# A graph network on one core: 12 of 68 edge chunks gathered instead of counted, and PSUM operands in the third pass

## The edit

Only 56 chunks are counted. The other 12 (`GTURNS`) are handled one a turn, a turn being four counted chunks, in both passes: the split features are stored to HBM (`x3_tables`), GpSimd gathers their rows tile by tile in three blocks of eight (`GB`), VectorE makes a one-hot of the destination within a window of 112 for each block (`match_gathered`), TensorE multiplies the one-hots with the gathered rows, and the sum is added to `acc` as the others are. In the third pass the node numbers, the gate weights, the products and the unweighted one-hot (`iota_ps`, `w_gate2_ps`, `prod_ps`, `hot01_ps`) lie in PSUM; the last two overlap, so there are waits on `hot_set` and `gate_dotted`.

```diff
+GTURNS = (NCH - 1) // (SLABS + 1) - 1
+GB = CT // GT
+NCC = NCH - GTURNS
+GT0 = NCC * CT
...
+    x3_tables = [nc.dram_tensor(f"x3_table{p}", [NP, 3 * XS], BF16, kind="Internal").ap() for p in range(2)]
+    counts = nc.dram_tensor("counts", [NCC, P, NT * CW], F16, kind="Internal").ap()
...
+        GROOM = 20
+
+        def row_of(t):
+            return gathered_x[:, t, :] if t < GROOM else gathered_x_more[:, t - GROOM, :]
...
+        dst_hot = [a[:, 0:GT * WIN // 2].bitcast(F16).rearrange("p (t n) -> p t n", t=GT)
+                   for a in (stage[:, :], t0[:, :, :].rearrange("p c f -> p (c f)"),
+                             t1[:, :, :].rearrange("p c f -> p (c f)"))]
+        gathered_sum = sb("gathered_sum", [WIN, DA])
...
+        iota_ps = psum[:, 5, 0:W]
+        w_gate2_ps = psum[:, 5, W:W + D]
+        prod_ps = slots[:, 24:24 + GT, 0:D]
+        hot01_ps = psum[:, 6, 0:GT * W].rearrange("p (t w) -> p t w", t=GT)
...
+        def turn_of(i, p):
+
+            return None if isinstance(i, int) else i + (p * GTURNS - 1)
+
+        def gathered_adds(i, p, k):
+
+            turn = turn_of(i, p)
+            return (p + (i > 0)) * GTURNS + 1 if turn is None else turn + 1 + (k == GB)
...
+            def store_table(p, c0, c1):
+                sp.dma_start(x3_tables[p].rearrange("(t p) f -> p t f", p=P)[:, c0 * C:c1 * C, :],
+                             x3[:, c0 * C:c1 * C, :, :].rearrange("p t i f -> p t (i f)")).then_inc(table_stored[p], 16)
+
+            sp.wait_ge(s_meta, 1)
+            sp.wait_ge(split1.bottom, NC)
+            store_table(0, 0, NC)
...
+            def gather_x(p):
+                pool.wait_ge(table_stored[p], 16 * (NC if p else 1))
+                with pool.Fori(1, GTURNS + 1) as i:
+                    turn = turn_of(i, p)
+                    for k in range(GB):
+
+                        pool.wait_ge(gath.used, turn * GB + k + 1)
+                        pool.nop(nofuse=True)
+                        nc.gpsimd.tensor_copy(row_now[:, k * GT:(k + 1) * GT],
+                                              row_index[:, bass.ds((i - 1) * CT + k * GT, GT)]).then_inc(gath.index, 1)
+                        pool.wait_ge(gath.index, turn * GB + k + 1)
+                        pool.nop(nofuse=True)
+                        for t in range(k * GT, (k + 1) * GT):
+                            pool.indirect_dma_start(
+                                row_of(t), None, x3_tables[p],
+                                bass.IndirectOffsetOnAxis(ap=row_now[:, t:t + 1].bitcast(U32), axis=0),
+                            ).then_inc(gath.rows[k], 16)
+
+            pool.wait_ge(s_meta, 1)
+            gather_x(0)
...
+            def multiply_gathered(turn, k, width, tiles):
+                for t in tiles:
+                    if t == 0:
+                        pe.wait_ge(gath.hot, turn * GB + k + 1)
+                        pe.wait_ge(gath.rows[k], (turn + 1) * 16 * GT)
+                        if k == 0:
+                            pe.wait_ge(gath.collected, turn + 1)
+                    mm = nc.tensor.matmul(psum[0:WIN, 7, 0:3 * width], dst_hot[k][:, t, :],
+                                          row_of(k * GT + t).rearrange("p (i f) -> p i f", i=3)[:, :, 0:width],
+                                          start=(k == 0 and t == 0), stop=(k == GB - 1 and t == GT - 1),
+                                          skip_group_check=True)
+                    if t == GT - 1:
+                        mm.then_inc(gath.used, 1)
+
+            def put_gathered(ps, turn, before, width):
+
+                pe.wait_ge(gath.collected, turn + 2)
+                pe.wait_ge(gath.added, turn + 1)
+                pe.wait_ge(ps.added, before)
+                nc.tensor.matmul(placed(width), gathered_sum[:, 0:width], ident[0:WIN, 0:WIN],
...
             def count_chunk(c, k, i):
+                turn = turn_of(i, 0)
                 for q in range(CP):
+                    if turn is not None and k < GB and 1 <= q <= 4:
+                        multiply_gathered(turn, k, DA, range(2 * q - 2, 2 * q))
+                    if turn is not None and k == GB and q == 3:
+                        put_gathered(count1, turn, c, DA)
                     pe.wait_ge(evacuated, CP * c + q + 1)
...
-                multiply(c, slabs[k], 4 + k % 2, D, 0, NT, count2.multiplied)
+                turn = turn_of(i, 1)
+                multiply(c, slabs[k], 4 + k % 2, D, 0, NT // 2, count2.multiplied)
+                if turn is not None and k == GB:
+                    put_gathered(count2, turn, c + 1, D)
+                multiply(c, slabs[k], 4 + k % 2, D, NT // 2, NT, count2.multiplied)
                 if not is_first(c):
-                    put(count2, c - 1, (k - 1) % 2, D)
+                    put(count2, c - 1, (k - 1) % 2, D, gathered_adds(i, 1, k))
+                if turn is not None and k < GB:
+                    multiply_gathered(turn, k, D, range(GT))
                 if isinstance(c, int) and c == 1:
...
+            def match_gathered(turn, i, k):
+                dve.wait_ge(gath.used, turn * GB + k + 1)
+                keys = key[:, bass.ds(GT0 + (i - 1) * CT + k * GT, GT)]
+                nc.vector.tensor_tensor(dst_hot[k], iota_lo[:, 0:WIN].unsqueeze(1).to_broadcast([P, GT, WIN]),
+                                        keys.unsqueeze(2).to_broadcast([P, GT, WIN]), ALU.is_equal)\
+                    .then_inc(gath.hot, 1)
+
+            def collect_gathered(turn, width):
+                bank = psum[0:WIN, 7, :]
+                to = gathered_sum[:, 0:width]
+                dve.wait_ge(gath.used, turn * GB + 2 * GB)
+                dve.wait_ge(gath.placed, turn + 1)
+                nc.vector.tensor_copy(to, bank[:, 0:width]).then_inc(gath.part, 1)
+                dve.wait_ge(gath.part, 2 * turn + 1)
+                nc.vector.tensor_tensor(to, to, bank[:, width:2 * width], ALU.add).then_inc(gath.part, 1)
+                dve.wait_ge(gath.part, 2 * turn + 2)
+                nc.vector.tensor_tensor(to, to, bank[:, 2 * width:3 * width], ALU.add).then_inc(gath.collected, 1)
+
+            def add_gathered(ps, turn, i, before, width):
+                at = dve.value_load(chunk_i[0:1, bass.ds(i + (NCC - 1), 1)], min_val=0, max_val=N)
+                dve.wait_ge(gath.placed, turn + 2)
+                dve.wait_ge(ps.added, before)
+                cols = acc[0:width, bass.ds(at, WIN)]
+                nc.vector.tensor_tensor(cols, cols, placed(width), ALU.add).then_inc(gath.added, 1)
...
+                    if q == 0 and turn is not None and k < GB:
+                        match_gathered(turn, i, k)
+                    if q == 6 and turn is not None and k == GB - 1:
+                        collect_gathered(turn, DA)
+                    if q == 7 and turn is not None and k == GB:
+                        add_gathered(count1, turn, i, c, DA)
...
             def spread_chunk(c, k, i):
+                turn = turn_of(i, 1)
+                if turn is not None and k < GB:
+                    match_gathered(turn, i, k)
+                if turn is not None and k == GB:
+                    add_gathered(count2, turn, i, c + 1, D)
                 collect(count2, c, k % 2, D)
                 if not is_first(c):
-                    add_chunk(count2, c - 1, (k - 1) % 2, D)
+                    add_chunk(count2, c - 1, (k - 1) % 2, D, gathered_adds(i, 1, k))
+                if turn is not None and k == GB - 1:
...
+            dve.wait_ge(node2.copied, NC)
+            nc.vector.tensor_copy(iota_ps, iota[:, 0:W]).then_inc(s_in_psum, 1)
+            nc.vector.tensor_copy(w_gate2_ps, w_gate2_sb[:, :]).then_inc(s_in_psum, 1)
+            dve.wait_ge(s_in_psum, 2)
+            over_tiles = iota_ps.unsqueeze(1).to_broadcast([P, GT, W])
...
-                nc.vector.tensor_tensor(hot01[:, :, :], over_tiles,
+                nc.vector.tensor_tensor(hot01_ps, over_tiles,
...
-                nc.vector.tensor_tensor(prod[:, :, :], hid[:, k, :, 0:D],
-                                        w_gate2_sb[:, :].unsqueeze(1).to_broadcast([P, GT, D]), ALU.mult)\
+                if not is_first(g):
+                    dve.wait_ge(pass3.hot_set, g)
+                nc.vector.tensor_tensor(prod_ps, hid[:, k, :, 0:D],
+                                        w_gate2_ps.unsqueeze(1).to_broadcast([P, GT, D]), ALU.mult)\
                     .then_inc(gate_prod, 1)
                 dve.wait_ge(gate_prod, g + 1)
-                nc.vector.tensor_reduce(gate_dot[:, :], prod[:, :, :], AX_X, ALU.add).then_inc(gate_dotted, 1)
+                nc.vector.tensor_reduce(gate_dot[:, :], prod_ps, AX_X, ALU.add).then_inc(gate_dotted, 1)
+                dve.wait_ge(gate_dotted, g + 1)
                 match(pass3, g)
 
...
-                nc.vector.tensor_tensor(hot[:, :, :], hot01[:, :, :], over_window(gate[:, :]), ALU.mult)\
+                nc.vector.tensor_tensor(hot[:, :, :], hot01_ps, over_window(gate[:, :]), ALU.mult)\
```

(135 more changed lines are left out.)

4 lines of the change are left out of this document (1 added, 3 removed).

## The program it belongs to

```python
# graph: 6250 nodes with 96 features, 206250 edges sorted by dst (each pair both ways, and loops)
def mean_agg(x):                                   # deg = number of edges into a node
    return segment_sum(x[src], dst) / max(deg, 1)
n1 = mean_agg(x); n2 = mean_agg(n1)
x = layernorm(x + 0.5 * n1 + 0.5 * n2)
e = concat([x[src], edge_attr])                    # 96 + 32 columns
messages = gelu(e @ mW1 + mb1) @ mW2 + mb2
gates = sigmoid(gelu(e @ gW1 + gb1) @ gW2 + gb2)
agg = segment_sum(messages * gates, dst)
u = gelu(concat([x, agg]) @ uW1 + ub1) @ uW2 + ub2
out = layernorm(x + layernorm(x + u) * ln_g + ln_b)
```

## Where the time went without the edit

| | before |
|---|---|
| profiled execution | 3692.39 us, span 3690.5 us |
| PE busy | 2613.4 us (71%) |
| DVE busy | 2119.9 us (57%) |
| ACT busy | 892.8 us (24%) |
| POOL busy | 1853.5 us (50%) |
| DMA | 416.86 MB, mean 113 GB/s |

### One profiled run, no edit

The page is one execution under the profiler, slowest core; times in us unless marked ns, Lnnn a source line. Parts: engine busy times, 40 slices in busy tenths (PEclk is TensorE's granted clock), DMA queues, the critical chain, the costliest instruction groups (busy, mean ns, idle before and its releaser), DMA issues. The chain is left out here.

```text
span 3690.5 us, 55780 instructions
## 1 busy us (share of the span) xinstructions
PE 2613.4 (71%) x16586; PEld 2242.2 (61%) x16587; DVE 2119.9 (57%) x4946; ACT 892.8 (24%) x1215; POOL 1853.5 (50%) x1687
## 2 busy tenths in 40 slices
PE   3999999996999955655665665555655655655655
PEld 2777777775777755555555555555555555555553
DVE  8999999984221164544544544544544544544557
ACT  2555555551000021111111111111111111111111
POOL 4000000002000037777777777777777777777774
PEclk6999999997999977777777777777777777777777
DMA  2333333335777623333333333333333333333320
GB/s 76 156 141 139 150 146 139 145 152 190 254 255 259 227 69 84 85 82 83 85 82 83 85 82 83 85 82 83 85 82 83 85 83 83 84 83 84 83 75 27
DMA packets 171124, 416.86 MB, mean 113 GB/s; under 512 B 67711, under 2 KB 127424, under 8 KB 153674
## 3 DMA queue, kind: packets, MB, share of 16 engines
q1 hardware_dynamic: 93706, 257.76, 18.9%
q0 software_dynamic: 77376, 158.57, 16.7%
HBM read 299.78 MB, written 116.41 MB: 113 GB/s over the span
## 5 line engine op out<-in xcount | busy, mean ns | idle before, releaser
L531 POOL DMA_INDIRECT room<-hidden_table,idx x1612 | 1736.6, 1077 | 504.6 <-issue 504.6
L772 PE MATMUL psum<-w_edge_sb,ea_sb 128*128 128x192 f32 x3232 | 1013.4, 501 | 884.4 <-DVE room L1353 882.8
L772 PEld LDWEIGHTS psum<-w_edge_sb,ea_sb 128*128 128x128 f32 x3232 | 940.3, 314 | 912.6 <-DVE room L1353 895.8
L1353 DVE TENSOR_TENSOR room<-room,psum 128x768 f32<-128x768 f32 x404 | 367.4, 951 | 1045.0 <-DMA room<-hidden_table,idx 1045.0
L615 PE MATMUL psum<-x,room 128*128 128x291 bf16 (+1 forms) x6664 | 922.3, 287 | 12.3 <-DVE x L1165 12.3
L615 PEld LDWEIGHTS psum<-x,room 128*128 128x128 f16 x6664 | 648.6, 97 | 202.2 <-DVE x L1165 12.6
L882 ACT ACTIVATE room<-room 128x768 f32<-128x768 f32 x404 | 340.7, 844 | 1613.0 <-DVE room L1353 1608.9
L853 ACT CAST room<-psum 128x784 f16<-128x784 f32 x544 | 435.0, 813 | 344.7 <-PE psum L608 344.7
L1081 DVE TENSOR_SCALAR okey<-iota_key,key_now 128x392 f16<-128x392 f16 (+2 forms) x1632 | 435.7, 334 | 0.5 <-PE psum L608 0.5
L608 PE MATMUL psum<-okey,ol 128*128 128x392 f16 (+2 forms) x2720 | 400.5, 281 | 40.6 <-DVE okey L1081 40.6
L505 POOL TENSOR_TENSOR x_nm<-x_nm,t 128x672 f32<-128x672 f32 x4 | 8.1, 2016 | 788.5 <-DVE t L1159 788.5
(11 more groups left out here) (154 smaller groups left out, 974.0 us busy)
## 6 DMA issues: line engine op xcount, KB each, us to landing
counts<-room SPq DMA_DIRECT2D x68, 1568.0 KB, 5.2
room<-counts SPq DMA_DIRECT2D x68, 1568.0 KB, 6.5
ea_sb<-in_ea SPq DMA_DIRECT2D x202, 128.0 KB, 2.3
room<-hidden_table,idx POOLq DMA_INDIRECT x1612, 2.8
hidden_table<-room SPq DMA_DIRECT2D x7, 672.0 KB, 3.5
idx<-in_src SPq DMA_DIRECT2D x202, 4.0 KB, 1.6
out_nodes<-room SPq DMA_DIRECT2D x7, 336.0 KB, 2.7
room<-in_dst SPq DMA_DIRECT2D x1, 808.0 KB, 5.0
```

Source lines behind the costliest of these rows:

```text
L531: pool.indirect_dma_start(hid[:, k, t, 0:D2], None, hidden_table, bass.IndirectOffsetOnAxis(ap=idx[:, k, t:t + 1].bitcast(U32), axis=0),). ...
L772: mm = nc.tensor.matmul(pre_ps[h][:, t, :], ea_sb[:, k, h * P:h * P + P], w_edge_sb[:, t, :], start=True, stop=True)
L1353: nc.vector.tensor_tensor(part, part, pre_ps[h], ALU.add).then_inc(pre_added, 1)
```

## A guess before measuring

GpSimd's gathers were taken to bound the third pass, VectorE the first, TensorE and then GpSimd the second. Terms -205, -86 and +18 us sum to -273 us, 3420 us; with 20 us for contention 3440 us, range 3375 to 3580 us.

## On the chip

New time over old: 0.9332, so faster.

The changed kernel takes 3447.03 us (3445.58 to 3448.57) against 3693.7 us of before in the same runs: the ratio is 0.9332, interval 0.9316 to 0.9348. The forecast was 3440 us, in a range of 3375 to 3580 us. The profiled execution of the changed kernel took 3446.37 us, its span is 3444.6 us.

A forecast was written before the change was run, and what follows sets the result against it.

The forecast's parts named there:

- The mechanism: Third pass: a gather takes 0.95 us while VectorE reads PSUM, 1.41 us under a product with both inputs in SBUF.
- The added waits: Third pass: the waits the change adds on VectorE lie in its idle time.
- the step that gave all 205 us to the placement: Third pass: products get a PSUM operand; if every gather falls to 950 ns, 1612 x 127 ns = 205 us go.
- The first pass: Twelve chunks less, -138 us; 12 turns with 4.3 us added each, +52 us; net -86 us, 20 us allowed for contention.
- That 24 gathers fit in a turn of the first pass: First pass: 24 gathers at 1.41 + 0.30 us need 41 us, within a turn of some 50 us.
- The strongest way to slower: First pass: never-pausing VectorE holds each gather to about 3.4 us, turn 82 us, kernel near 3790 us; slower 0.11.
- The second pass: TensorE-bound before; 24 gathers take 33 us a turn against TensorE's 29 us, so GpSimd limits: 444 us, +18 us.

## Looking back

### Why the prediction was right, and where its terms were off

The main cause of the gain is that in the third pass VectorE's products no longer hold GpSimd's gathers back. GpSimd issues 1612 gathers there, one after the other, and after the change their time and the issue time between them (1527.6 + 490.8 = 2018 us) are the whole pass. The mean gather fell from 1077 to 948 ns, and the pass from 2226.2 to 2017.5 us, 208.7 of the 245.9 us by which the spans of the two profiled executions differ. In the trace of before 595 gathers take over 1.1 us, about three in each of the 202 groups; after the change one does. The forecast had 205 us, from every gather falling to 950 ns. The size was right, but only in part for the reason given: two things freed the gathers, the operands in PSUM and an added wait.

- **The mechanism** (a gather that starts under a VectorE product with both inputs in SBUF is held back until it ends; one input in PSUM frees it) was right. In the kernel before a gather that started 0.35 us into the gate product, both inputs in SBUF, took 1.41 us and ended 0.8 us after the product; after the change one that starts 0.50 us into it takes 0.95 us. With one input of each product in PSUM and the outputs in SBUF the mean gather was 950 ns; with the outputs alone in PSUM it was 992 ns, as the gate product still read SBUF twice and held one gather in each group. The Trainium skill's page SBUF — State Buffer, section Who interferes with whom, has the rule that a VectorE instruction with two SBUF inputs contends with a GpSimd instruction that reads SBUF, and one with at most one SBUF input outside the two-port modes does not. By that rule all three products of a group (the gate product, the match, which is the unweighted one-hot, and the weighted one-hot) are free after the change, and the trace agrees: 948 ns a gather. But in the changed kernel nearly only the gate product still has gathers starting under it (in 199 of 202 groups). For the weighted one-hot the evidence is the run with the outputs alone in PSUM, where it read the unweighted one-hot from PSUM and a gather that started 0.2 us into it took 0.95 us. For the match it is thin: one gather that started 0.17 us into it in the changed kernel took 0.95 us, where with all operands back in SBUF one that started 0.10 us into it took 1.41 us.
- **The added waits** were said to lie in VectorE's idle time, and to matter no further. They cost nothing (with all operands back in SBUF and only the other wait, on the weighted one-hot of the group before, kept, the third pass took 2222.4 us against 2226.2 us of before), but one of them, VectorE's wait for the reduction of the gate product ahead of the match, matters: with all operands back in SBUF and the waits kept, the kernel took 3595.63 us, not the about 3656 us that the loss of all 208.7 us would give; with the wait ahead of the match taken out as well, 3644.69 us; and the kernel before with this wait alone took 3627.64 us, ratio 0.9829. It starts the match 0.00 to 0.02 us after a gather instead of 0.2 us ahead of one, so two of eight gathers are held back instead of three. So the step that gave all 205 us to the placement was wrong: with the wait in place the placement is worth 142 us of the third pass (2159.8 to 2017.5), and the wait had taken the other 63 (2222.4 to 2159.8). What the placement is worth without the wait was not run.
- **The first pass**: -86 us were summed and 20 us set aside for contention, -66 in all; measured were -66.5 us, and that it fits so closely is luck, as the terms were off and cancelled. A counted chunk was put at 11.5 us and takes 752.0 / 68 = 11.06, so 12 of them save 133 and not 138 us. A turn was put at 4.3 us of added work. With seven of eight gathers left out, and taken off the 5.7 us for which two memsets of that run alone held VectorE, the pass took 679.3 us; less 56 chunks of 11.06 us that leaves 60 us, about 5 a turn. The gathers' contention is the remaining 685.5 - 679.3 = 6 us, not 20; as the first pass took 685.0 to 691.4 us in the traces of five kernels that do the same work in it, it can be up to 12.
- **That 24 gathers fit in a turn of the first pass** was right, with more room than was thought. Beside the one-hots the median gather took 1076 ns (those into `room`) and the longest 2192 ns; GpSimd waits for TensorE, and its last gather of the pass starts at 662.0 us, 94 us before the last one-hot. The strongest way to slower, 3.4 us a gather, did not come. The trace of the gather's line in the first pass (ns min/median/max, first and last start), and the timeline of that pass:

```profile
L599 POOL DMA_INDIRECT room<-x_table,row_now x240: 942/1076/2192, 95.8 to 656.9; - x120
L599 POOL DMA_INDIRECT t<-x_table,row_now x48: 942/1000/2062, 126.8 to 662.0; - x48
```

```profile
378.70 2.06 POOL L599 DMA_INDIRECT room<-x_table,row_now  x1 [0.30 <-issue]
...
402.33 0.95 POOL L599 DMA_INDIRECT room<-x_table,row_now  x1 [0.30 <-issue]
...
421.71 0.21 POOL L594 COPY row_now<-row_index 128x8 int32 x1 [10.77 <-PE psum L740]
```

- **The second pass** becomes bound by GpSimd, as forecast: a turn takes 33.4 us on the mean (33 forecast), and with seven of eight gathers left out the stretch falls from 568.5 to 499.7 us. The change costs 27 us there, 18 were forecast. Of the 9 us more the twelve turns account for 5, the other 4 are not assigned. With one gather of eight the stretch is 42 us shorter than the 541.4 us of before, so 69 us are paid here for gathers that the first pass takes for 6 to 12.

### What to carry to other kernels

Where GpSimd's gathers set the pace, look in the timeline at what VectorE runs when a gather starts late or lasts long, and give VectorE products with two SBUF inputs one input in PSUM; the output could stay in SBUF here. Before that is done, even the order matters: here a product of VectorE that started just after a gather cost the gather nothing, one that started 0.2 us ahead cost it about 0.3 us. Work moved to an idle engine should be sized pass by pass: seven of eight of 288 gathers cost 6 to 12 us in a pass of 685 us with a busy VectorE, and 69 us in a stretch of 569 us, where they set the pace.

### What was not expected

- A wait made the kernel before 63 us faster, 3627.64 against 3691.08 us, since the engines run in a fixed rhythm of about 11 us a group (2226.2 us for 202 groups), and the wait moved one instruction past the start of a gather. The margin is small: with the wait the match starts 0.00 to 0.02 us after the gather in 194 of 202 groups, and in three of the others, where a gather started 0.10 us into the match, that gather took 1.41 us.
- The contention is not even in both directions. The match that started 0.00 to 0.02 us after a gather lasted 0.70 to 0.72 us, against 0.68 us when it started first: it was held for some 0.03 us and not for the 0.95 us of the gather. Two memsets of GpSimd, in contrast, of 5.21 and 1.19 us, held VectorE's one-hots in the first pass for 5.7 us in all. The Trainium skill's page SBUF — State Buffer says in the section Who interferes with whom of a VectorE instruction in a two-port mode that whoever issues first gets the shared pair for the whole instruction and the other fully blocks. The memsets fit that (6.4 us of memset, 5.7 us of stall), though no trace here shows in which mode the one-hots ran. In the section Summary: rules for kernel authors the same page of the Trainium skill says of a VectorE instruction with two SBUF inputs beside a GpSimd one that reads SBUF that the second to issue blocks until the first finishes. For a gather that starts first the measurement differs (0.03 us of 0.95), and it decides.
